# Audio tower layer on eight cores: the prologue's loads, matmuls and weight splits in another order

## The chip, the cores and the metric

One Trainium2 chip, all 8 of its cores. The 32 batches are shared out four to a core, every core holds every weight, and nothing passes between cores. The metric is the device time in microseconds (us) of the slowest core.

## The reference

```python
h = gelu(X[:, 1:] @ W1 + X[:, :1] @ W2 + b)                  # per batch: 255 tokens x 256, exact gelu
h = h + attn(layernorm(h))    # 16 heads of 64: softmax(q k^T / 8 + bias[bucket(k - q), head]) v, then @ o_w^T
h = h + ffn(layernorm(h))     # 768 wide: (silu(x wg^T) * (x wu^T)) @ wd^T; wg, wu, wd are int32 times 1/127
```

Inputs and output are float32: x is 32 x 256 x 256, the q, k, v weights together 3072 x 256.

## The kernel before

**Split arithmetic.** A float32 operand is used as a high part rounded to fp32r (a copy) and a low part (original minus high); a product takes three matmuls, high-high, high-low and low-high (`split_mm`, its matmul is L477). So each weight has to be split before use. The weights come in 22 pieces: 0 and 1 are the first half of the query weights, 2 and 3 the first half of the key weights, 4 and 5 the first half of the value weights, 6 to 11 the second halves in the same order, 12 to 15 the output projection, 16 to 21 the integer weights of the feed-forward part. Pieces arrive in ten loads (0, 1, 2: first halves of q, k, v; 3, 4, 5: second halves; 6: output projection; 7, 8, 9: gate, up, down). A high part is an ACT copy (`piece_high`, L817), for integer pieces a Pool copy (L429); a low part is a DVE subtraction (`piece_low`, L1014 and L1016), for pieces 12 to 15 a Pool subtraction (L387). Semaphores count pieces in order: one for high parts, one for DVE's low parts.

**Prologue.** SP issues the loads of w2, w1, the tokens of batches 0 to 3 and weight loads 0 to 2, waits until the bias rows are stored (`rel_stored`), then issues bias windows 0 to 7 (eight loads of 384 KB, read back from DRAM) between the weight loads 3 to 9. ACT issues four small loads (readout, b_row, emb, one_hot) and, at L982, the store of the bias rows. PE runs 16 warm-up matmuls on a constant tile (`keep_warm`, L518), the readout product (L485, L486), the bias-row product of `emb_sb` and `hot_sb` (L790), then the tokens of batch 0 (split, L477 and L507), of batches 1 to 3 (plain float32, L502 and L507), the transposes of the first layer norm of batch 0 (L526) between the two tiles of batch 2, and `queries_keys(0, 0)`. ACT applies gelu (L833), splits w1 and the pieces 0 to 5, loads the Exp table (L993). DVE does the low parts, the layer norm statistics and the first normalisation (L1048). Pool makes constants, the high part of batch 0's tokens (L382) and the inverse root (L392).

**Steps.** Then 32 steps follow, G = 8 * batch + head pair, software-pipelined in one order written out by hand for each engine (`step` on PE, ACT, DVE and Pool). In step G, PE makes q and k of pair G+1 (L477), probabilities times values of pair G-2 (L590), the projection of pair G-3 (L477), the scores of pair G (L561), the transposes of pair G-1's probabilities (L578). DVE adds the bias and takes the row extreme (L1085), makes low parts of q, k (L1061), transposed probabilities (L1093) and values (L1069), inverts sums (L1099), adds up heads (L1121, L1123). ACT does the exponentials (L861), high parts (L847, L854, L868) and moves heads (L873). Pool scales the probabilities (L409), splits the heads (L415, L417) and normalises for all layer norms but the first and the last (L399). The feed-forward part of batch i-1 lies between the steps of batch i. The tables `HI_AT`, `LO_AT`, `POOL_LO_AT` and `INT_HI_AT` say after which step an engine splits which of the pieces 6 to 21. The value matmuls of batch 0 that need pieces 10 and 11, `values(0, 2)` and `values(0, 3)`, are late in steps 2 and 3.

## Time and profile before

| | |
|---|---|
| time of the slowest core, median of 3 runs | 269.63 us (268.84 to 271.06) |
| the profiled execution's own time | 269.96 us |
| its span on the slowest core (core 1) | 267.8 us |
| spans of its eight cores | 263.1 to 267.8 us |
| PE, DVE, ACT, Pool busy, share of the span | 91%, 78%, 68%, 57% |

Times in views count from the start of the span. The own time is 2.2 us above the span: what lies around it. PEclk is the granted TensorE clock, as a share of full speed.

### The profile page before, as it was taken

What the parts mean: (1) busy time and instruction counts of PE and PEld (TensorE: products, weight loads), DVE (VectorE), ACT (ScalarE), POOL (GpSimd) and SP (SyncE); (2) the same over time, 40 slices, a digit from 0 to 9 for tenths busy, and PEclk for the clock granted to TensorE, in tenths of its full rate; (3) what the DMA queues carried; (4) which work ended last, traced back from release to release, by engine and by line L of the source; (5) the groups of instructions that cost most, each with busy time, mean ns of one, the idle gap of its engine ahead of it and who ended that gap; (6) DMA issues with size and microseconds to landing.
All of it is one profiled execution on the core that took longest, in us unless ns stands there. A gap on an engine that the chain in (4) does not pass through costs nothing.

```text
span 267.8 us, 6181 instructions; the slowest of 8 cores (263.1 to 267.8 us)
## 1 busy us (share of the span) xinstructions
PE 243.5 (91%) x2262; PEld 222.2 (83%) x2262; DVE 210.1 (78%) x635; ACT 180.9 (68%) x499; POOL 152.2 (57%) x194
## 2 busy tenths in 40 slices
PE   8695797997879979999999999999999999888893
PEld 5395686997768868999999998999999999778793
DVE  0334569989889999988977999989778999877562
ACT  2127488687868877778877577888775788874061
POOL 4110023898758556985754669857445676573142
PEclk9779597999999999999999999999999999999998
DMA  4849999400000000000000100000001000000001
GB/s 125 237 141 209 211 280 329 175 2 0 0 4 1 2 1 2 0 2 4 0 2 0 41 1 4 0 2 0 2 4 40 1 2 2 0 4 0 21 21 44
DMA packets 8938, 12.85 MB, mean 48 GB/s; under 512 B 925, under 2 KB 6346, under 8 KB 8906
## 3 DMA queue, kind: packets, MB, share of 16 engines
q1 hardware_dynamic: 8504, 12.32, 16.7%
q8 instruction: 20, 0.33, 0.5%
q10 hardware_dynamic: 402, 0.11, 0.2%
q14 instruction: 12, 0.10, 0.1%
HBM read 11.34 MB, written 1.08 MB: 46 GB/s over the span
## 4 chain that ended last, share of the span: by engine, by line
PE 62%; DVE 17%; ACT 10%; issue 5%; DMA 3%; POOL 1%; ACTq 1%; POOLq 0%; DVEq 0%
PE ps L477 37%; PE ps L561 8%; PE ps L590 8%; ACT prob L861 5%; PE ps L578 4%; DVE prob L1085 4%; DMA hot_sb<-one_hot 3%; DVE pT L1093 2%; PE ps L502 2%; DVE qk L1061 2%; ACT qk L847 1%; DVE heads L1121 1%; PE ps L526 1%; DVE v L1069 1%; ACT pT L868 1%
## 5 line engine op out<-in xcount | busy, mean ns | idle before, releaser
L409 POOL TENSOR_TENSOR prob<-prob,inv 128x510 f32<-128x510 f32 x63 | 64.3, 1037 | 59.7 <-DVE inv L1099 59.4
L861 ACT ACTIVATE prob<-prob,neg_top 128x255 f32<-128x255 f32 x128 | 63.5, 501 | 9.6 <-DVE neg_top L1085 9.6
L868 ACT ACTIVATE pT<-ps 128x512 fp32r<-128x512 f32 x64 | 34.8, 596 | 32.2 <-PE ps L578 32.2
L477 PE MATMUL ps<-xnT,wqk_hi 128*128 128x256 f32 x256 | 48.5, 288 | 3.1 <-DVE wqk_lo L1014 2.7
L1085 DVE CUSTOM_DVE_ANT_0 prob<-ps,bias 128x255 f32<-128x255 f32 x128 | 47.3, 420 | 4.7 <-PE ps L561 3.8
L590 PE MATMUL ps<-pT,v 128*128 128x256 f32 x256 | 39.3, 291 | 8.9 <-DVE pT L1093 8.5
L477 PEld LDWEIGHTS ps<-xnT,wqk_hi 128*128 128x128 f32 x256 | 39.8, 190 | 5.5 <-issue 3.0
L590 PEld LDWEIGHTS ps<-pT,v 128*128 128x128 f32 x256 | 34.0, 191 | 11.8 <-DVE pT L1093 10.1
L1093 DVE TENSOR_TENSOR pT<-ps,pT 128x512 fp32r<-128x512 f32 x64 | 41.6, 684 | 0.1
L477 PE MATMUL ps<-xnT,wqk_lo 128*128 128x256 f32 x128 | 35.9, 281 | 0.0
L561 PE MATMUL ps<-qk 64*128 64x256 f32 x384 | 32.7, 305 | 1.5 <-DVE qk L1061 1.5
L561 PEld LDWEIGHTS ps<-qk 64*128 64x128 f32 x384 | 25.9, 194 | 5.9 <-issue 2.0
L477 PE MATMUL ps<-wo_hi,oT 128*128 128x256 f32 x128 | 28.1, 282 | 0.8 <-DVE oT L1113 0.8
L1061 DVE TENSOR_TENSOR qk<-ps,qk 128x512 fp32r<-128x512 f32 x32 | 21.8, 683 | 4.9 <-ACT qk L847 4.9
L477 PE MATMUL ps<-wv_hi,xnT 128*128 128x512 f32 x64 | 24.7, 427 | 0.3 <-DVE neg_top L1085 0.3
L861 ACT ACTIVATION_READ_ACCUMULATOR prob<-prob,neg_top 128x1 f32 x128 | 24.4, 191 | 0.0
L417 POOL TENSOR_TENSOR oT<-heads,oT 128x256 fp32r<-128x256 f32 x31 | 22.9, 739 | 2.5
L477 PEld LDWEIGHTS ps<-xnT,wqk_lo 128*128 128x128 f32 x128 | 24.2, 189 | 0.0
L477 PEld LDWEIGHTS ps<-wo_hi,oT 128*128 128x128 f32 x128 | 22.0, 190 | 1.1 <-DVE oT L1113 1.0
L873 ACT ACTIVATE moved<-ps 128x512 f32<-128x512 f32 x32 | 19.1, 597 | 4.8 <-PE ps L590 4.3
L578 PE MATMUL ps<-ident,prob 64*128 64x64 f32 x512 | 21.6, 224 | 0.4 <-POOL prob L409 0.4
L415 POOL CAST oT<-heads 128x256 fp32r<-128x256 f32 x31 | 12.3, 398 | 15.2 <-DVE heads L1123 14.9
(121 smaller groups left out, 478.7 us busy)
## 6 DMA issues: line engine op xcount, KB each, us to landing
...
xt<-x_cols SPq DMA_DIRECT2D x4, 256.0 KB, 7.5
...
wd_raw<-w_down SPq DMA_DIRECT2D x1, 768.0 KB, 14.6
```

What stands on the lines that cost most here:

```text
L409: pool.tensor_tensor(pr, pr, by, ALU.mult).then_inc(prob_done, 1)
L417: pool.tensor_tensor(oT[:, g % 2, 1, :], heads[:], oT[:, g % 2, 0, :].bitcast(F32), ALU.subtract).then_inc(o_lo, 1)
L477: mm = pe.matmul(dst, lhs(a, k), rhs(b, k), start=(start and n == 0), stop=(stop and n == last), skip_group_check=skip)
L561: mm = pe.matmul(ps[:, bank_s[hh], t * T:(t + 1) * T], qk[r, g % 2, a, t * P:(t + 1) * P], qk[r, g % 2, b, T:2 * T], start=(n == 0), stop= ...
L578: mm = pe.transpose(ps[:, bank_t[half], c:c + DH], prob[r, g % 2, hh, t, k * P:(k + 1) * P], ident[r, r])
L590: mm = pe.matmul(ps[:, bank_a, hh * T:(hh + 1) * T], v[:, k, g, hh * P:(hh + 1) * P], pT[:, hh, b, k, :], start=(b == 0 and k == 0 and hh ...
L861: ex = act.activation(pr, pr, ACT.Exp, bias=neg_top[:, g % 2, hh, t:t + 1], scale=-1.0, accum_out=total[:, g % 2, hh, t:t + 1])
L868: act.activation(transposed(0, half), transposed_in(half), ACT.Copy).then_inc(pT_hi, 1)
L873: act.activation(moved[:], ps[:, bank_a, :], ACT.Copy).then_inc(o_moved, 1)
L1061: dve.tensor_tensor(qk[:, g % 2, 1], ps[:, bank_qk, :], qk[:, g % 2, 0].bitcast(F32), ALU.subtract).then_inc(qk_lo, 1)
L1085: ins = dve.tensor_tensor_reduce(prob[:, g % 2, hh, t, 0:S], ps[:, bank_s[hh], t * T:t * T + S], falling(2 * g + hh, WINDOW - 1 - b0), 1.0 ...
L1093: dve.tensor_tensor(transposed(1, half), transposed_in(half), transposed(0, half).bitcast(F32), ALU.subtract).then_inc(pT_lo, 1)
```

## The change

- SP's first loads go out in another order (w1, tokens of batch 0, one_hot, w2, then weight loads 0 to 2 in turn with the tokens of batches 1 to 3); one_hot moves from ACT's queue to SP's. Behind the wait for the bias rows the loads run 4, 3, 6, 5 instead of 3, 4, 5, 6 between the bias windows.
- PE does the bias-row product ahead of the readout product, the transposes ahead of batch 2's tokens and `queries_keys(0, 0)` ahead of batch 3's. The warm-up matmuls inside the prologue go from 4 + 4 to 3 + 3 + 6 + 3 + 3. ACT and DVE follow that order.
- Each piece has a semaphore of its own for its high and its low part. Pool takes over pieces 3 and 5 whole, and the low parts of 8 and 9. The tables place the pieces 6 to 21 in other steps, and `values(0, 2)` and `values(0, 3)` come one step later.
- Pool computes minus the mean (one 128 x 2 operation per layer norm) and normalises by an addition and a multiplication instead of a subtraction and a multiplication.

```diff
-        QK_FIRST, V_FIRST, QK_ALL, V_ALL = 4, 6, 10, 12
+        Q_FIRST, K_FIRST, V_FIRST, Q_REST, K_REST, V_REST = (0, 1), (2, 3), (4, 5), (6, 7), (8, 9), (10, 11)
+        WO_FIRST = 12
         integer_pieces = [n for n, p in enumerate(pieces) if p[3]]
-        FIRST_INT = min(integer_pieces)
-        POOL_PIECES = tuple(range(V_ALL, FIRST_INT))
-        def dve_count(n):
-            return n + 1 - sum(k <= n for k in POOL_PIECES)
-        def pool_count(n):
-            return sum(k <= n for k in POOL_PIECES)
-        HI_AT = {0: (6, 7, 8,), 1: (9, 10, 11,), 2: (12, 13,), 4: (14, 15,)}
-        LO_AT = {0: (6, 7,), 1: (8, 9, 10,), 2: (11,), 4: (16,), 5: (17,), 6: (18,), 7: (19,), 8: (20,),
-                 9: (21,)}
-        POOL_LO_AT = {2: (12,), 3: (13,), 5: (14,), 7: (15,)}
-        INT_HI_AT = {3: (16,), 4: (17,), 5: (18,), 6: (19,), 7: (20,), 8: (21,)}
+        HI_AT = {0: (8, 9), 1: (6, 7), 2: (12, 10, 11), 3: (13,), 4: (14,), 5: (15,)}
+        POOL_HI_AT = {3: (16, 17), 5: (18, 19), 6: (20,), 7: (21,)}
+        LO_AT = {1: (6,), 2: (7,), 3: (10, 11), 4: (16,), 5: (17,), 6: (18,), 7: (19,), 8: (20,), 9: (21,)}
+        POOL_LO_AT = {0: (8,), 1: (9,), 2: (12,), 4: (13,), 6: (14,), 7: (15,)}
+        SQUARES_AT = {5: (16,), 6: (17,), 7: (18,), 8: (19,), 9: (20,), 10: (21,)}
...
-        piece_hi = sem("piece_hi")
-        int_hi = sem("int_hi")
-        piece_lo = sem("piece_lo")
-        wo_piece_lo = sem("wo_piece_lo")
+        piece_hi = [sem(f"piece_hi{n}") for n in range(len(pieces))]
+        piece_lo = [sem(f"piece_lo{n}") for n in range(len(pieces))]
...
+                sp.dma_start(w1[:], tok_w[0:D, :].rearrange("(k p) n -> p k n", p=P)).then_inc(w1_in, 16)
+                load_x(0)
+                sp.dma_start(hot_sb[:], one_hot).then_inc(hot_in, 16)
                 sp.dma_start(w2[:], tok_w[D:2 * D, :].rearrange("(k p) n -> p k n", p=P)).then_inc(r_in, 16)
-                sp.dma_start(w1[:], tok_w[0:D, :].rearrange("(k p) n -> p k n", p=P)).then_inc(w1_in, 16)
-                for batch in range(B):
-                    load_x(batch)
-                for j in range(3):
-                    load_weights(j)
+                load_weights(0)
+                load_x(1)
+                load_weights(1)
+                load_x(2)
+                load_weights(2)
+                load_x(3)
                 sp.wait_ge(rel_stored, 16)
                 load_bias(0)
-                load_weights(3)
                 load_weights(4)
                 load_bias(1)
-                load_weights(5)
+                load_weights(3)
                 load_weights(6)
                 load_bias(2)
+                load_weights(5)
                 load_bias(3)
                 load_weights(7)
                 load_bias(4)
...
+                def piece_high(n):
+                    loaded, hi, _, _, j, _ = pieces[n]
+                    pool.wait_ge(piece_in[j], 16)
+                    pool.tensor_copy(hi, loaded).then_inc(piece_hi[n], 1)
                 def piece_low(n):
                     loaded, hi, lo, _, _, _ = pieces[n]
-                    pool.wait_ge(piece_hi, n + 1)
-                    pool.tensor_tensor(lo, loaded, hi.bitcast(F32), ALU.subtract).then_inc(wo_piece_lo, 1)
+                    pool.wait_ge(piece_hi[n], 1)
+                    pool.tensor_tensor(lo, loaded, hi.bitcast(F32), ALU.subtract).then_inc(piece_lo[n], 1)
...
                 def layer_rstd(n, batch):
                     pool.wait_ge(ln_eps[n], count(1, batch))
+                    if (n, batch) not in ((0, 0), (1, B - 1)):
+                        pool.tensor_scalar(minus_mean[:, n, :], mean_var[:, n, :, 0], -1.0, None, ALU.mult
+                                           ).then_inc(ln_minus_mean[n], 1)
                     pool.tensor_tensor(rstd[:, n, :], var_eps[:, n, :], minus_half[:], ALU.pow
                                        ).then_inc(ln_rstd[n], 1)
                 def normalise(n, batch):
                     pool.wait_ge(ln_rstd[n], count(1, batch))
+                    pool.wait_ge(ln_minus_mean[n], batch + n)
                     src = token_tile(batch)
                     for t in range(TT):
-                        ins = pool.tensor_scalar(normed[:, t, :], src[:, t, :], mean_var[:, n, t, 0:1],
-                                                 rstd[:, n, t:t + 1], ALU.subtract, ALU.mult)
+                        ins = pool.tensor_scalar(normed[:, t, :], src[:, t, :], minus_mean[:, n, t:t + 1],
+                                                 rstd[:, n, t:t + 1], ALU.add, ALU.mult)
                     ins.then_inc(ln_done[n], 1)
...
+                for n in (K_FIRST[1], V_FIRST[1]):
+                    piece_high(n)
+                    piece_low(n)
...
                     for n in POOL_LO_AT.get(G, ()):
                         piece_low(n)
-                    for n in INT_HI_AT.get(G, ()):
-                        integer_high(n)
+                    for n in POOL_HI_AT.get(G, ()):
+                        piece_high(n)
...
-                def keep_warm(n, width=D):
+                def keep_warm(n, width=D, bank=bank_qk):
                     for _ in range(n):
-                        pe.matmul(ps[:, bank_qk, 0:width], warm[:, 0:P], warm[:, 0:width],
+                        pe.matmul(ps[:, bank, 0:width], warm[:, 0:P], warm[:, 0:width],
                                   start=True, stop=True)
...
-                    if batch == 0 and g % 4 == 0:
-                        pe.wait_ge(piece_lo, QK_ALL if g else QK_FIRST)
                     for j in range(2):
+                        if batch == 0 and g % 4 == 0:
+                            for n in ((Q_FIRST, K_FIRST), (Q_REST, K_REST))[g // 4][j]:
+                                pe.wait_ge(piece_lo[n], 1)
...
                     if batch == 0 and n % 2 == 0:
-                        pe.wait_ge(piece_lo, V_ALL if n else V_FIRST)
+                        for m in V_REST if n else V_FIRST:
+                            pe.wait_ge(piece_lo[m], 1)
...
-                    if batch == 0 and g == 0:
-                        pe.wait_ge(wo_piece_lo, pool_count(V_ALL))
-                    elif batch == 0 and g % 2 == 0:
-                        pe.wait_ge(wo_piece_lo, pool_count(V_ALL + g // 2))
+                    if batch == 0 and g % 2 == 0:
+                        pe.wait_ge(piece_lo[WO_FIRST + g // 2], 1)
...
                     def late():
-                        if G == 2:
+                        if G == 3:
                             pe.wait_ge(v_lo, count(4, 0, 1))
                             values(0, 2)
-                        if G == 3:
+                        if G == 4:
                             pe.wait_ge(v_lo, count(4, 0, 2))
                             values(0, 3)
...
                 pe.wait_ge(warm_set, 1)
                 keep_warm(WARM_UP)
+                pe.wait_ge(hot_in, 32)
+                pe.matmul(ps[0:H, bank_s[0], 0:REL], emb_sb[:], hot_sb[:], start=True, stop=True
+                          ).then_inc(rel_mm, 1)
+                keep_warm(3)
                 pe.wait_ge(r_in, 48)
                 pe.wait_ge(consts, 9)
                 readouts()
-                pe.wait_ge(hot_in, 32)
-                pe.matmul(ps[0:H, bank_s[0], 0:REL], emb_sb[:], hot_sb[:], start=True, stop=True
-                          ).then_inc(rel_mm, 1)
-                keep_warm(4)
+                keep_warm(3)
                 tokens(0)
-                keep_warm(4)
+                keep_warm(6)
                 tokens(1)
-                tokens(2, [0])
                 norm_transposed(0, 0)
-                tokens(2, [1])
+                keep_warm(3)
+                tokens(2)
+                queries_keys(0, 0)
+                keep_warm(3, bank=bank_f)
                 tokens(3)
-                queries_keys(0, 0)
                 run(partial(step, True), 0, BRANCH_AT)
...
-                    if G == 3:
+                    if G == 4:
                         values_hi(0, 2)
...
-                    if G == 4:
+                    if G == 5:
                         values_hi(0, 3)
...
-                    for n in LO_AT.get(G - 1, ()):
-                        if n >= FIRST_INT:
-                            sum_lo(n)
+                    for n in SQUARES_AT.get(G, ()):
+                        sum_lo(n)
                     for n in HI_AT.get(G, ()):
                         piece_high(n)
...
+                act.dma_start(emb_sb[:], emb).then_inc(hot_in, 16)
                 act.dma_start(rt[:], readout.rearrange("(k p) n -> p k n", p=P)).then_inc(r_in, 16)
                 act.dma_start(b_row[:], tok_b.rearrange("(a n) -> a n", a=1)).then_inc(r_in, 16)
-                act.dma_start(emb_sb[:], emb).then_inc(hot_in, 16)
-                act.dma_start(hot_sb[:], one_hot).then_inc(hot_in, 16)
                 act.wait_ge(consts, 3)
                 act.activation(table[:, 0:1], table[:, 1:2], ACT.Gelu).then_inc(table_set, 1)
-                readouts_high()
                 w1_high()
                 act.wait_ge(rel_out, 1)
                 act.dma_start(rel_dram[:, 0:REL], rel_sb).then_inc(rel_stored, 16)
+                readouts_high()
                 gelu(0)
+                piece_high(0)
+                piece_high(1)
                 gelu(1)
-                piece_high(0)
                 norm_hi(0, 0)
-                piece_high(1)
+                piece_high(2)
                 gelu(2)
+                queries_keys_hi(0, 0)
+                piece_high(4)
                 gelu(3)
-                piece_high(2)
-                piece_high(3)
                 act.wait_ge(table_set, 1)
                 act.activation(table[:, 0:1], table[:, 1:2], ACT.Exp).then_inc(table_set, 1)
-                queries_keys_hi(0, 0)
-                piece_high(4)
-                piece_high(5)
                 run(step)
...
-                    if G == 3:
+                    if G == 4:
                         values_lo(0, 2)
...
-                    if G == 4:
+                    if G == 5:
                         values_lo(0, 3)
...
-                dve.wait_ge(r_hi, 1)
-                dve.tensor_tensor(r_rows[R_LO:R_LO + B, :], ps[0:B, bank_t[0], 0:D],
-                                  r_rows[0:B, :].bitcast(F32), ALU.subtract).then_inc(r_lo, 1)
                 dve.wait_ge(w1_split_hi, 1)
                 dve.tensor_tensor(w1_lo[:], w1[:], w1_hi[:].bitcast(F32), ALU.subtract
                                   ).then_inc(w1_split_lo, 1)
                                   ).then_inc(rel_out, 1)
                 x_low(0)
                 x_low(1)
+                dve.wait_ge(r_hi, 1)
+                dve.tensor_tensor(r_rows[R_LO:R_LO + B, :], ps[0:B, bank_t[0], 0:D],
+                                  r_rows[0:B, :].bitcast(F32), ALU.subtract).then_inc(r_lo, 1)
                 layer_sums(0, 0, gelu_done)
                 layer_var(0, 0)
+                piece_low(0)
                 normalise(0, 0)
-                piece_low(0)
+                piece_low(1)
                 norm_lo(0, 0)
-                piece_low(1)
                 piece_low(2)
-                piece_low(3)
                 queries_keys_lo(0, 0)
                 piece_low(4)
-                piece_low(5)
                 run(step)
```

## Rows read from the trace of the kernel before

**Rows 1.** Page: busy time of each engine, core 1
```profile
PE 243.5 (91%) x2262; PEld 222.2 (83%) x2262; DVE 210.1 (78%) x635; ACT 180.9 (68%) x499; POOL 152.2 (57%) x194
```

**Rows 2.** Stretches, core 1: busy (x count) of each engine, PEclk, DMA share, GB/s
```profile
20.00:40.00 20.00, 15.44 (x105) 12.86 (x103) 10.89 (x25) 13.21 (x30) 2.07 (x2) 0.83 0.97 232
40.00:60.00 20.00, 18.00 (x169) 16.40 (x170) 18.22 (x56) 15.92 (x44) 14.10 (x16) 0.91 0.52 173
60.00:80.00 20.00, 15.85 (x170) 14.49 (x172) 17.66 (x49) 15.34 (x43) 15.06 (x18) 1.00 0.00 1
...
120.00:140.00 20.00, 20.00 (x215) 19.05 (x212) 17.12 (x55) 16.11 (x47) 12.17 (x17) 1.00 0.01 2
```

**Rows 3.** Cores: span and mean granted TensorE clock
```profile
core 1: 267.8 us, clock 0.965
core 2: 263.1 us, clock 0.984
```

**Rows 4.** Chain of waits, core 1: start, length, what
```profile
2.27 7.22 DMA hot_sb<-one_hot
...
9.53 1.45 PE ps L790 x2
...
23.01 0.66 ACT xt L833 x2
...
24.22 1.30 DVE wqk_lo L1014 x2
...
25.66 1.75 PE ps L477 x12
...
28.89 1.65 PE ps L561 x12
```

**Rows 5.** Timeline of the prologue, core 1: start, length, engine, line
```profile
4.89 1.85 PE L485 MATMUL ps<-w,rt 128*4 128x256 f32 x4
...
12.18 0.55 PE L477 MATMUL ps<-w_hi,x_hi 128*128 128x256 f32 x1
...
15.30 1.05 PE L518 MATMUL ps<-warm 128*128 128x256 f32 x4
...
16.70 0.37 SPq L328 DMA_DIRECT2D bias<-bias_rows  x1
...
18.45 1.03 PE L502 MATMUL ps<-w,xt 128*128 128x256 f32 x4
...
20.70 0.69 DVE L1055 TENSOR_TENSOR xnT<-ps,xnT 128x512 fp32r<-128x512 f32 x1
```

**Rows 6.** Timeline of PE, core 1: scores of steps 1 and 8
```profile
38.64 0.96 PE L561 MATMUL ps<-qk 64*128 64x256 f32 x12
...
85.42 0.98 PE L561 MATMUL ps<-qk 64*128 64x256 f32 x12
```

**Rows 7.** DMA issues, core 1: KB each, median us from issue to landing
```profile
xt<-x_cols SPq DMA_DIRECT2D x4, 256.0 KB, 7.5
...
w<-tok_w SPq DMA_DIRECT2D x2, 256.0 KB, 3.5
```

**Rows 8.** Chain of waits, core 2: start, length, what
```profile
2.22 5.81 DMA hot_sb<-one_hot
...
22.66 2.85 PE ps L477 x12
```

**Rows 9.** Timeline of PE, core 2: scores of step 8
```profile
80.76 0.98 PE L561 MATMUL ps<-qk 64*128 64x256 f32 x12
```

**Rows 10.** Bias window issued at 22.48 us, core 1
```profile
DMA to landing us min/median/max: 16.6/16.6/16.6
```

**Rows 11.** Low half of wo, core 1: ns min/median/max, first and last start
```profile
L387 POOL TENSOR_TENSOR wo_lo<-wo_raw,wo_hi x4: 1282/1647/2012, 47.6 to 79.5; 128x512 fp32r<-128x512 f32 x4
```

**Rows 12.** Low half of wg, core 1: ns min/median/max, first and last start
```profile
L1014 DVE TENSOR_TENSOR wg_lo<-wg_raw,wg_hi x2: 1073/1363/1653, 58.8 to 64.8; 128x768 fp32r<-128x768 int32 x2
```

**Rows 13.** Groups of Pool, core 1
```profile
L399 POOL TENSOR_SCALAR normed<-xt,mean_var,rstd 128x256 f32<-128x256 f32 x12 | 14.6, 1225 | 0.3
```

19 lines of the change are left out of this document (7 added, 12 removed).

## The prediction, made before the result was known

> **What bounds the kernel now.** I read four views in this order. The page's first line puts PE at 91% of the span [rows 1], and the stretches say where the rest lies: from 120 us PE is busy 20.00 of 20 us, while between 20 and 80 us it is busy 15.4, 18.0 and 15.9 of 20 [rows 2]. So the steps of batches 1 to 3 run at PE's own pace, and time can only be won before about step 12. In 20 to 40 us the DMA engines are busy 0.97 of the time and DVE only 10.9 us; in 40 to 80 us DVE is the busy one with 18.2 and 17.7 us and DMA fades. Third, the chain of waits: it begins with a DMA, the 7.22 us of one_hot, then comes the bias-row product [rows 4]; the tokens of batch 0 start at 12.18 us [rows 5]. Nearer step 0 the reader is to see a detour. The low half of the normalised tokens, xnT, is ready at 20.70 + 0.69 = 21.4 us [rows 5], but `queries_keys(0, 0)`, which needs it, starts at 25.66 us [rows 4]: ACT does gelu(3) first at 23.01 us, because it stands ahead of the key pieces in its order, gelu(3) needs the tokens of batch 3, and only then come the copies and DVE's low halves at 24.22 us. Fourth, the cores: the same work takes 267.8 us on core 1 and 263.1 us on core 2 [rows 3]. Their scores of step 8 lie at 85.42 and 80.76 us [rows 6, 9], 4.7 us apart, as much as the spans. The whole difference is made before step 8.
>
> The profiled execution took 269.96 us, 2.2 us over its span and 0.3 us over the median of 269.63 us. I work in positions on core 1, then correct for the core that will be the slowest.
>
> **Part 1, up to the tokens of batch 0 (12.18 us).** The order becomes: one_hot lands, bias-row product, 3 warm-ups, w2 lands, readout product, 3 warm-ups, tokens. w2 goes from first to fourth on SP; SP issues one load every 0.4 to 0.5 us [rows 5], so it is issued near 2.2 us. The trace has no fourth load of that kind. The first two took 3.5 us to land, the token loads behind them 7.5 us [rows 7]; a load of the saturated stretch took 16.6 us [rows 10]. That gives a landing at 5.7, 9.7 or 18.8 us. I take 9.0, near the token loads, whose place it takes. Then the readout product: 1.85 us for its first four passes [rows 5] and some 0.7 for the other two, and 3 warm-ups at 1.05/4 each: 9.0 + 2.6 + 0.8 = 12.4 us. So part 1 brings nothing, +0.2 us, with ends of -1.3 us (one_hot and w2 at 3.5 us, then the 1.45 us product [rows 4] sets the pace) and +6 us, if w2 lands 5 us later than a token load. What hides the readout product today is the wait for one_hot; that cover goes, which is why an earlier one_hot alone does not help.
>
> By the Trainium skill, *DMA: Bandwidth & Descriptors*, section Queues, rings and completion order, each DMA engine takes turns between the queues that have work. On ACT's own queue one_hot took turns with SP's loads; on SP's it stands behind 512 KB. By that rule its landing could be no better than now, in place of two to three us earlier; the bias rows would then be stored no earlier.
>
> **Part 2, tokens to the scores of step 0 (12.2 to 28.9 us, 16.7 us).** New order on PE, from 12.2: tokens(0) as now 3.1 us to 15.3; 6 warm-ups at 0.26 us, 16.9; tokens(1), two tiles of 1.03 us [rows 5], 19.0; transposes 0.5, 19.5; 3 warm-ups at full clock 0.4; tokens(2) 2.1, 22.0; `queries_keys(0, 0)` 1.75 us [rows 4], 23.7; 3 warm-ups and tokens(3) 2.5, 26.2; scores. Beside it: ACT's copy and DVE's low half of xnT (0.6 + 0.7) end at 20.8, hidden by tokens(2); the key pieces no longer stand behind gelu(3), since ACT does pieces 0, 1, 2 and DVE 0, 1, 2 by then, and Pool piece 3 (a copy under 0.9 us and a low half of 1.3 to 2.0 us [rows 11]) between 17.8 and 20.7. The copies of q and k and their low halves (1.4 us) end at 25.1, under tokens(3). So scores at 26.2 instead of 28.9: **-2.7 us**. Of this the ten additional warm-ups cost 1.5 to 2.6 us. If Pool's piece 3 were late the cover is tokens(2), 1.3 us. Ends: -4.5 (tokens at full clock) and 0.
>
> **Part 3, step 0.** From the scores of step 0 to those of step 1 it takes 38.64 - 28.89 = 9.75 us on core 1 [rows 4, 6], with PE at half clock for much of it: PEclk is 0.83 over 20 to 40 us [rows 2]. PE's own work there is scores 0.96 us, two value products and two of q and k at about 1.4 us each at full clock, transposes 0.7: 7.3 us, and I add 0.7 for the wait for the low halves of q and k: 8.0 us. PE is without a gap from 12 us on, where today it idles from 22.9 to 25.6 us, so I expect full clock (2.4 GHz) here: **-1.7 us**. Ends: 0 (the clock falls all the same) and -2.4.
>
> **Part 4, steps 1 to 8 (46.8 us on core 1 [rows 6]).** DVE's low halves in steps 0, 1, 2, 3 were 2, 3, 1, 0 and become 0, 1, 1, 2, ACT's copies 3, 3, 2, 0 become 2, 2, 3, 1. DVE is the pace here. A low half is 0.65 us [rows 4]: -2 of them before the scores of step 2, and +2 in step 3, where the wait moves too: `values(0, 2)` stands late in step 3 and wants pieces 10 and 11, the last of which DVE makes right before it adds the bias of step 3. PE waits up to 0.7 us there, and the projection and the scores of step 4 are queued behind it. The value low halves move by one step, no more and no less work. Pool's new low halves of 8 and 9 lie in steps 0 and 1, where Pool is idle but for 2 us; in step 3 it has two casts, about 1.7 us, beside 3.2 us of other work in a step of 6 to 7 us. I charge **-0.8 us**, by DVE's rows; ends -3 (also no half clock in 40 to 60 us, PEclk 0.91 there [rows 2]) and +3 (each step 0.4 us longer).
>
> **Part 5, at nothing.** The loads behind the bias rows: SP waits until 16.70 us today [rows 5] with the DMA engines idle before it; with the row product first this is up to 3 us earlier, and with it all of pieces 6 to 21. No engine waits for them now. What needs cover is load 5, moved behind load 6 and bias window 2. One semaphore per piece replaces counts with the same meaning: a few waits more on PE, 0. Pool's normalisation by addition: 12 instructions of 1.22 us [rows 13]. It may get faster by all of that or stay; PE is full where they lie [rows 2], so either is 0. The additional 128 x 2 operation costs Pool under 0.75 us each; without PE's cover it would delay a transposition by that.
>
> **The sum.** +0.2 - 2.7 - 1.7 - 0.8 = -5.0 us on core 1, step 8 at 80.4 us, where core 2 has it today [rows 9]. But core 2 gains less, since it did not lose the 1.46 us on one_hot [rows 4, 8] nor as much to the clock; and another core will be the unlucky one. I put 1 us back: -4.0 us. From the median that is 269.63 - 4.0 = **265.7 us**, from the profiled own time 266.0. Its own range is 264 to 266.9.
>
> **Rivals.**
> *A, the prologue's gain is lost again by late weights.* ACT's copies stand in a fixed order: in step 2 piece 12 and then 10 and 11, and moving the heads is queued behind them. Load 5 is the seventh load after the bias rows, 3.7 MB in. The one at this place today, bias window 2, landed at 22.48 + 16.6 = 39.1 us [rows 10]. The new step 2 reaches those copies near 38 to 39 us. If the bias rows are stored no earlier (the DMA engines are emptied no earlier either), ACT and behind it DVE and PE wait 1 to 3 us. For it: DMA at 0.97 in 20 to 40 us [rows 2]. Against it: no weight was waited for so far. -4 + 2 = 267.6 us, within 1%.
> *B, the clock stays up.* If PE keeps full clock also in the tokens and in steps 1 to 3, part 2 and 4 give their ends, half of 1.8 and 2.2 us more: 263.5 us. For it: at half clock `queries_keys(0, 0)` took 2.85 us on core 2 [rows 8] against 1.75 us. Against it: PE will still idle from 4.9 us until one_hot lands.
> *C, slower: Pool and DVE get in each other's way.* Pool's low half takes 1.28 or 2.01 us, DVE's of wg 1.07 or 1.65 us [rows 11, 12]: 0.6 to 0.7 us more when the two run together. The change puts four more subtractions and two casts on Pool. If each of some 13 pieces of steps 0 to 8 pays 0.6 us on DVE, which is the pace there, that is 8 us; it decides from 5 us on. 269.6 - 4 + 7 = 272.6 us. Against it: most of these pairs already meet today.
> By the Trainium skill, *SBUF — State Buffer*, section Who interferes with whom, a DVE instruction with two SBUF inputs contends with a Pool instruction that reads SBUF. The two levels in the rows agree with it, and it speaks against moving pieces to Pool.
> *D, the change does not do what it says*: one_hot lands no earlier and w2 late, part 1 costs 3 us: 268.7 us, within 1%.
>
> **How the numbers follow.** Chances: forecast 0.50, A 0.22, B 0.10, C 0.08, D 0.10. A measurement of this kernel can tell about 1%, 2.7 us, from no change. Faster by over 1% (under 266.9) is the forecast and B: 0.60. Within 1% is A and D: 0.32. Slower is C: 0.08. The range, 262.5 to 269.2 us, holds all but C and the edges.
>
> **What would show it.** In the new profile: tokens(0) near 12.4 us, `queries_keys(0, 0)` near 22, scores of step 0 near 26.2, step 1 near 34.2, step 8 near 80.4 us; PEclk 1.0 over 20 to 36 us; the first bias window issued near 14 us; ACT not waiting for wv_raw; Pool's normalisation shorter or not with no wait of PE changed. It is wrong if w2 lands after 12 us, if pieces are waited for in step 2, or if steps 1 to 8 take over 48 us.

## The result, and the profile after

The changed kernel takes 271.7 us (median of 20 runs) beside 269.85 us for the kernel before on the same chips (20 runs). The ratio is 1.007, with a 95% interval of 1.0049 to 1.0091. So it is slower by 0.7%, within 1%, and 2.5 us above the top of the range. The profiled execution has spans from 264.4 to 269.5 us, with core 0 the slowest. The view of the cores after (span, mean granted TensorE clock):

```profile
core 0: 269.5 us, clock 0.994
core 1: 266.8 us, clock 0.974
core 2: 264.4 us, clock 0.981
```

On the page, PE's own busy time is what it was [rows 1], and Pool has 12 instructions more:

```profile
PE 243.4 (90%) x2272; PEld 221.3 (82%) x2272; DVE 212.2 (79%) x631; ACT 180.1 (67%) x497; POOL 154.3 (57%) x206
```

The page says little more, so I went by positions: where tokens(0) and the scores of steps 0 to 8 start on PE, in the timelines of all eight cores. Each number below is a mean over the eight cores (the prediction worked on core 1 alone), in us. E5, E9 and the others are the experiments further down. The last column is the median time. In some executions, whatever the kernel, the cores of a die run at a lower clock; they are left out of all ratios, and of the times given for E10, E11 and E15.

| | tokens(0) | scores 0 | 0→1 | 1→2 | 2→3 | 3→4 | 4→5 | 5→6 | 6→7 | 7→8 | scores 8 | time |
|---|---|---|---|---|---|---|---|---|---|---|---|---|
| before | 11.30 | 28.01 | 9.26 | 6.38 | 7.11 | 6.06 | 6.38 | 6.07 | 7.55 | 6.63 | 83.45 | 269.85 |
| after | 12.12 | 26.47 | 10.20 | 4.76 | 7.09 | 9.22 | 6.30 | 6.63 | 8.21 | 6.56 | 85.45 | 271.7 |
| E1 | 12.07 | 26.62 | 8.10 | 4.88 | 7.10 | 8.63 | 6.32 | 6.52 | 7.95 | 6.60 | 82.73 | 269.03 |
| E3 | 11.64 | 24.71 | 10.23 | 5.01 | 6.93 | 8.84 | 6.31 | 6.56 | 8.08 | 6.58 | 83.24 | 269.81 |
| E5 | 12.21 | 26.70 | 8.11 | 6.13 | 7.19 | 6.06 | 6.32 | 6.58 | 7.35 | 6.63 | 81.07 | 265.79 |
| E6 | 10.80 | 26.23 | 12.82 | 5.69 | 6.56 | 9.23 | 6.55 | 6.57 | 8.08 | 6.58 | 88.31 | 274.79 |
| E8 | 12.62 | 25.92 | 8.11 | 6.01 | 7.69 | 6.06 | 6.36 | 6.58 | 7.35 | 6.63 | 80.69 | 265.01 |
| E9 | 10.30 | 22.17 | 8.10 | 6.10 | 7.28 | 6.06 | 6.33 | 6.58 | 7.35 | 6.63 | 76.61 | 262.34 |
| E13 | 12.60 | 27.13 | 10.20 | 4.70 | 7.09 | 8.07 | 6.06 | 6.47 | 7.82 | 6.63 | 84.17 | 269.06 |

The scores of step 8 come 2.0 us later than before and the time is 1.9 us longer, so the whole difference is again made before step 8. The prologue gains 1.5 us up to the scores of step 0 and step 1 gains 1.6 us. Step 0 loses 0.9, step 3 loses 3.2, and steps 5 and 6 together lose 1.2 us. Steps 1 to 8 take 48.8 us (46.2 before). The chain of waits of the slowest core, core 0, shows each place (start, length, what):

```profile
1.74 5.44 DMA hot_sb<-one_hot
...
7.23 1.88 PE ps L791 x2
...
10.04 1.80 PE ps L489 x4
...
19.39 2.03 DVE normed L1047 x2
...
28.17 0.91 PE ps L567 x12
...
34.11 0.53 ACT wqk_hi L823
...
34.70 1.28 POOL wqk_lo L389
35.98 2.00 POOL prob L415 x2
...
38.03 0.47 PE ps L584 x8
...
49.87 1.17 DVE wv_lo L1013
...
52.18 1.09 DVE wv_lo L1013
...
53.40 4.61 PE ps L481 x18
```

**Step 0.** PE's own work of step 0 ends near 35.7 us. It then waits for the probabilities of pair 0, and Pool has not begun them. By the code, the low half of piece 8 stands ahead of `normalise_probs(0)` in Pool's order. It wants the high part, which ACT copies only at 34.11 us. The waits of core 0 between 30 and 60 us (engine, line, what it waited for: us in total, times, longest) name it at the top, and further down the wait of step 3:

```profile
POOL wqk_lo L389 <- ACT wqk_hi L823: 11.1, 1, 11.1
...
PE ps L481 <- DVE wv_lo L1013: 2.0, 1, 2.0
```

On PE (timeline, core 0; in brackets the idle time before and what ended it):

```profile
37.12 0.47 PE L584 MATMUL ps<-ident,prob 64*128 64x64 f32 x8 [1.37 <-POOL prob L415]
```

**Step 3.** The timelines of Pool, DVE and PE on core 0 (start, length). Pool:

```profile
50.66 2.06 POOL L384 CAST wg_hi<-wg_raw 128x768 fp32r<-128x768 int32 x2
```

DVE:

```profile
49.87 1.39 DVE L1013 TENSOR_TENSOR wv_lo<-wv_raw,wv_hi 128x512 fp32r<-128x512 f32 x1
52.18 1.07 DVE L1013 TENSOR_TENSOR wv_lo<-wv_raw,wv_hi 128x512 fp32r<-128x512 f32 x1
```

PE:

```profile
49.28 0.28 PE L481 MATMUL ps<-wo_lo,oT 128*128 128x256 f32 x1
...
53.40 0.48 PE L481 MATMUL ps<-wv_hi,xnT 128*128 128x512 f32 x1 [1.96 <-DVE wv_lo L1013]
...
55.94 0.63 PE L481 MATMUL ps<-xnT,wqk_hi 128*128 128x256 f32 x2
56.36 0.41 PE L481 MATMUL ps<-xnT,wqk_lo 128*128 128x256 f32 x1
```

DVE's two low halves of the value weights lie beside Pool's two casts. They take 1.39 and 1.07 us, where E10 below has 0.69 us for the second. PE idles 1.96 us. From 54.4 us on one matmul of 256 columns takes 0.41 us, where it took 0.28 us before the wait. The granted clock, which is 1.00 over 50 to 53 us, is 0.73 over 53 to 56 us, so part of the time goes by at 1.2 GHz instead of 2.4. So it is on six of the eight cores (9.6 us from the scores of step 3 to those of step 4). On cores 1 and 4 PE idles the same 1.96 us, the matmuls behind it keep their pace, and the step takes 8.06 us.

**Prologue.** Core 0 against core 2, both in the changed kernel. Timeline of PE, core 0:

```profile
7.23 1.88 PE L791 MATMUL ps<-hot_sb,emb_sb 32*16 32x511 f32 x2 [2.27 <-DMA hot_sb<-one_hot]
...
13.52 0.41 PE L481 MATMUL ps<-w_hi,x_hi 128*128 128x256 f32 x1
```

Timeline of PE, core 2:

```profile
5.35 1.09 PE L791 MATMUL ps<-hot_sb,emb_sb 32*16 32x511 f32 x2 [0.39 <-DMA hot_sb<-one_hot]
...
7.46 1.03 PE L489 MATMUL ps<-w,rt 128*4 128x256 f32 x4 [0.47 <-DMA w<-tok_w]
...
9.39 0.28 PE L481 MATMUL ps<-w_hi,x_hi 128*128 128x256 f32 x1
```

Core 0 idles 2.27 us, and everything up to the end of tokens(0) then runs at about half pace. Core 2 idles 0.39 us and runs at full pace: the same product takes 1.09 us, and tokens(0) starts 4.1 us earlier. The 16 warm-up matmuls ahead of the wait took 3.78 us on both cores, about 0.24 us each, which is half pace too. On cores 3, 5 and 7 the bias-row product still takes 1.02 to 1.03 us behind a wait of 1.8 to 2.0 us, and only the readout passes behind it are slow (1.70 to 1.87 us). On the slowest core one_hot landed at 1.74 + 5.44 = 7.18 us, before at 9.49 us [rows 4].

**First layer norm.** The chain has DVE's first normalisation at 2.03 us. Pool makes piece 3 beside it, and PE idles before the transposes (timelines of Pool and PE, core 0):

```profile
19.31 0.61 POOL L384 CAST wqk_hi<-wqk_raw 128x512 fp32r<-128x512 f32 x1
...
20.00 1.27 POOL L389 TENSOR_TENSOR wqk_lo<-wqk_raw,wqk_hi 128x512 fp32r<-128x512 f32 x1
```

```profile
21.47 0.66 PE L530 MATMUL ps<-ident,normed 128*128 128x128 f32 x4 [1.96 <-DVE normed L1047]
```

**Step 6.** From the scores of step 6 to those of step 7 it takes 7.8 us on five cores and 8.9 us on cores 2, 3 and 6; with the old tables (E5) 7.35 us on every core. Timelines of DVE and PE, core 3 of the changed kernel:

```profile
71.53 1.82 DVE L1013 TENSOR_TENSOR wu_lo<-wu_raw,wu_hi 128x768 fp32r<-128x768 int32 x1
```

```profile
74.30 0.94 PE L517 MATMUL ps<-ident 128*128 128x128 f32 x6 [0.68 <-DVE heads L1122]
...
76.99 1.22 PE L596 MATMUL ps<-pT,v 128*128 128x256 f32 x4 [1.29 <-DVE pT L1092]
```

DVE's low half of piece 18 now lies beside Pool's low half of piece 14 and its cast of piece 20. It takes 1.82 us (E5, beside one cast: 1.35), and DVE adds up the heads behind it, for which PE waits 0.68 us (E5: 0.20). Behind the wait of 1.29 us that every core has, the four products then take 1.22 us on cores 2, 3 and 6, and 0.73 to 0.75 us on the others.

**Pool's addition.** The tile of normalised tokens after 50 us, core 0 (ns minimum, median, maximum; first and last start), took 1225 ns before [rows 13]:

```profile
L405 POOL TENSOR_SCALAR normed<-xt,minus_mean,rstd x12: 554/558/560, 58.1 to 215.1; 128x256 f32<-128x256 f32 x12
```

### The profile page after: what moved, and what is told of

It reads as the page before. It is cut to its first block, busy times and chain, and to the rows that moved or that the text cites. A ratio compares the mean times of both kernels' runs of the same rounds, so it can differ in the third digit from the quotient of the medians.

```text
span 269.5 us, 6214 instructions; the slowest of 8 cores (264.4 to 269.5 us)
## 1 busy us (share of the span) xinstructions
PE 243.4 (90%) x2272; PEld 221.3 (82%) x2272; DVE 212.2 (79%) x631; ACT 180.1 (67%) x497; POOL 154.3 (57%) x206
## 4 chain that ended last, share of the span: by engine, by line
PE 54%; DVE 22%; ACT 9%; issue 8%; POOL 3%; DMA 2%; SPq 0%; POOLq 0%; DVEq 0%
PE ps L481 33%; PE ps L567 6%; PE ps L596 6%; ACT prob L867 5%; DVE prob L1084 5%; PE ps L584 3%; DVE pT L1092 3%; DMA hot_sb<-one_hot 2%; DVE heads L1120 2%; DVE stats L1029 2%; DVE qk L1060 2%; PE ps L530 1%; PE ps L506 1%; POOL prob L415 1%; ACT qk L853 1%
## 5 line engine op out<-in xcount | busy, mean ns | idle before, releaser
L481 PE MATMUL ps<-xnT,wqk_hi 128*128 128x256 f32 x256 | 49.1, 290 | 0.9 <-DVE qk L1060 0.6
L567 PE MATMUL ps<-qk 64*128 64x256 f32 x384 | 31.4, 296 | 0.0
L567 PEld LDWEIGHTS ps<-qk 64*128 64x128 f32 x384 | 24.7, 185 | 4.3 <-issue 0.2
L481 PE MATMUL ps<-wv_hi,xnT 128*128 128x512 f32 x64 | 24.0, 416 | 2.3 <-DVE wv_lo L1013 2.0
L584 PEld LDWEIGHTS ps<-ident,prob 64*128 64x128 f32 x512 | 20.1, 139 | 3.3 <-POOL prob L415 1.7
```

What stands on the lines that cost most here:

```text
L481: mm = pe.matmul(dst, lhs(a, k), rhs(b, k), start=(start and n == 0), stop=(stop and n == last), skip_group_check=skip)
L567: mm = pe.matmul(ps[:, bank_s[hh], t * T:(t + 1) * T], qk[r, g % 2, a, t * P:(t + 1) * P], qk[r, g % 2, b, T:2 * T], start=(n == 0), stop= ...
L584: mm = pe.transpose(ps[:, bank_t[half], c:c + DH], prob[r, g % 2, hh, t, k * P:(k + 1) * P], ident[r, r])
```

## The experiments

Ratios are against the kernel before, run on the same chip, with the 95% interval; positions are means over eight cores. All edits are on the changed kernel unless said otherwise.

**E1, the low half of piece 8 behind the probabilities of step 0.**

```diff
-        POOL_LO_AT = {0: (8,), 1: (9,), 2: (12,), 4: (13,), 6: (14,), 7: (15,)}
+        POOL_LO_AT = {1: (8, 9,), 2: (12,), 4: (13,), 6: (14,), 7: (15,)}
```

> The changed kernel with one entry moved: Pool makes the low half of piece 8 in step 1 behind the scaling of the probabilities of pair 0, not in step 0 ahead of it. Theory (Pool's queue): in the changed kernel Pool waits for ACT's copy of piece 8 before it can scale the first probabilities, and PE's transposes and the scores of step 1 wait behind it; steps 0 to 1 fall from 10.2 us on every core to 7.3 to 8 us, and the time falls by 1 to 2.5 us, to a ratio of 0.997 to 1.003 against the kernel before. Rival (the stretch of 10.2 us is set by ACT's table load and the value copies): it stays at 10 us and the ratio at 1.007.

0.9964 (0.9934 to 0.9993), 269.03 us. Step 0→1 takes 8.10 us instead of 10.20. Timeline of Pool, core 0 of E1:

```profile
30.26 1.04 POOL L415 TENSOR_TENSOR prob<-prob,inv 128x510 f32<-128x510 f32 x1 [8.08 <-DVE inv L1098]
31.72 1.04 POOL L415 TENSOR_TENSOR prob<-prob,inv 128x510 f32<-128x510 f32 x1 [0.42 <-DVE inv L1098]
33.33 2.53 POOL L389 TENSOR_TENSOR wqk_lo<-wqk_raw,wqk_hi 128x512 fp32r<-128x512 f32 x2 [0.57 <-ACT wqk_hi L823]
```

Now the probabilities come at 30.26 us and the low half waits behind them without anyone waiting for it. One place in Pool's order was worth 2.1 us of step 0 and 2.7 us of the time. In the mean 0.6 us of the latter is step 3, where only three cores of this execution lose the pace and not six.

**E2, the value low halves one step earlier.**

```diff
-        LO_AT = {1: (6,), 2: (7,), 3: (10, 11), 4: (16,), ...
+        LO_AT = {1: (6,), 2: (7, 10, 11), 4: (16,), ...
```

> The changed kernel with DVE's low halves of pieces 10 and 11 at the end of step 2, not in step 3; values(0, 2) stays in step 3. Theory: PE's wait for piece 11 in step 3 (1.9 us on core 0), and the half clock that follows it on six of eight cores, go; steps 3 to 4 fall from 9.2 us (mean) to 6.5 to 7, steps 2 to 3 rise by 0.7 to 1.4; ratio 1.000 (0.997 to 1.003). Rival (the wait only moves to step 2, where DVE is full too): steps 2 to 3 rise by as much as steps 3 to 4 fall, ratio 1.007.

1.0108 (1.0059 to 1.0157), 272.37 us. Step 3→4 shrinks to 6.92 us, but 2→3 grows from 7.09 to 10.48. Timeline of DVE, core 3 of E2:

```profile
45.89 2.45 DVE L1013 TENSOR_TENSOR wv_lo<-wv_raw,wv_hi 128x512 fp32r<-128x512 f32 x2
```

The two low halves take 2.45 us there too; Pool's low half of piece 12 and its splitting of the heads lie beside them. In step 2 they stand ahead of the probabilities on DVE, and PE idled 3.84 us for the transposed ones. The wait had only been moved, and grew by it: 3.4 us more in step 2 against 2.3 us less in step 3. The mechanism of step 3 stayed open by this run; E10 and E13 look at it again.

**E3, Pool's pieces 3 and 5 behind the first normalisation.**

```diff
                 layer_rstd(0, 0)
+                pool.wait_ge(ln_done[0], 1)
                 for n in (K_FIRST[1], V_FIRST[1]):
```

> The changed kernel with one wait more: Pool begins pieces 3 and 5 only when DVE's first normalisation is done. Theory (Pool's copy and subtraction hold up DVE): the two normalisations take 0.75 us together as in the kernel before, not 2.0, and the transposes come 1.2 us earlier after the tokens of batch 0; then Pool's piece 3 is ready 1.5 to 2 us later, still under the tokens of batch 2, so the scores of step 0 come 1.0 us earlier and the time falls by 0.5 to 1 us. Rival: the normalisation is slow for another reason and stays at 2.0 us, or queries_keys(0, 0) now waits for Pool and nothing is gained: ratio 1.007 or above.

1.001 (0.9983 to 1.0036), 269.81 us. From tokens(0) to the scores of step 0 it takes 13.07 us instead of 14.35, and the scores of step 8 come 2.2 us earlier. Of that 0.5 us is an earlier tokens(0), which the edit does not touch, and 0.4 us is step 3. The tile of normalised tokens, core 0, first the changed kernel, then E3:

```profile
L1047 DVE TENSOR_SCALAR normed<-xt,mean_var,rstd x2: 675/1052/1428, 19.4 to 20.0; 128x256 f32<-128x256 f32 x2
```

```profile
L1048 DVE TENSOR_SCALAR normed<-xt,mean_var,rstd x2: 409/412/414, 17.3 to 17.6; 128x256 f32<-128x256 f32 x2
```

Beside Pool's cast and low half one tile takes 1.43 us instead of 0.41. It lies on the chain.

**E4, the edits of E1, E2 and E3 together.**

> The changed kernel with the three edits of the other kernels of this call together. Theory: their gains add, since they lie in different stretches: 3.5 to 6 us below the changed kernel, ratio 0.985 to 0.994 against the kernel before. Rival (DVE is the pace of steps 1 to 8 whatever is moved): less than 2 us below the changed kernel, ratio 1.000 or above.

0.9957 (0.9936 to 0.9978), 268.92 us: step 0→1 8.10, 2→3 10.40, 3→4 6.98 us. E1's gain stays. Of E3's, 1.1 us of earlier scores of step 0 is left; E2 takes 3.3 us in step 2 and gives 2.2 us in step 3. In all 2.8 us below the changed kernel, where 3.5 to 6 were expected.

**E5, the new prologue with the step tables, value products and loads 3 to 6 of before.**

```diff
-        HI_AT = {0: (8, 9), 1: (6, 7), 2: (12, 10, 11), 3: (13,), 4: (14,), 5: (15,)}
-        POOL_HI_AT = {3: (16, 17), 5: (18, 19), 6: (20,), 7: (21,)}
-        LO_AT = {1: (6,), 2: (7,), 3: (10, 11), 4: (16,), ...
-        POOL_LO_AT = {0: (8,), 1: (9,), 2: (12,), 4: (13,), 6: (14,), 7: (15,)}
+        HI_AT = {0: (6, 7, 8), 1: (9, 10, 11), 2: (12, 13), 4: (14, 15)}
+        POOL_HI_AT = {3: (16,), 4: (17,), 5: (18,), 6: (19,), 7: (20,), 8: (21,)}
+        LO_AT = {0: (6, 7), 1: (8, 9, 10), 2: (11,), 4: (16,), ...
+        POOL_LO_AT = {2: (12,), 3: (13,), 5: (14,), 7: (15,)}
...
```

> The changed kernel with the part for steps 0 to 9 put back as before: the tables for pieces 6 to 21, values(0, 2) and values(0, 3) in steps 2 and 3, weight loads 3 to 6 in the old order. Theory (the change loses in the steps what it wins in the prologue): the scores of step 0 come at 26.5 us (mean) as in the changed kernel, steps 0 to 1 take 8 us, and the rest as before (6.3, 7.1, 6.1, 6.4, 6, 7.5, 6.6), so step 8 at 80.5 us against 83.5 before, ratio 0.989 (0.985 to 0.993). Rival (the earlier start is given back whatever the tables say, since DVE is the pace): step 8 at 83 us or later, ratio 0.998 or above.

0.9829 (0.9762 to 0.9896), 265.79 us. By the medians the new tables, with the places of the value products and loads that go with them, cost 5.9 us of time, and the rest of the change gives 4.1 us (2.8 to 6.4 by the interval). Both places of loss are gone, 8.11 and 6.06 us. What the tables give is step 1→2 (4.76 against 6.13 us).

**E6, the prologue of before with the new tables** (orders of SP, ACT, DVE, PE and Pool before step 0 as in the kernel before).

> The changed kernel with the prologue put back as before (first loads, order of PE, ACT and DVE up to step 0, pieces 3 and 5 on ACT and DVE); tables, loads behind the bias rows and the place of the values as changed. Theory: the steps lose about 3.5 us against before, scores of step 0 at 28.0 us as before, steps 0 to 1 at 10.2, steps 3 to 4 at 8 to 9.6, step 8 at 87 us, ratio 1.013 (1.009 to 1.017). Rival (steps are slow only because the new prologue runs into them too early): ratio 1.003 or below.

1.0166 (1.0096 to 1.0236), 274.79 us. This is the other half of E5: the tables alone lose, 5.9 us against E7, which has the same prologue and semaphores and the old tables. Step 0→1 is longest here (12.82 us), step 3→4 is 9.23 us as in the changed kernel. The scores of step 0 were expected at 28.0 us as before and come at 26.23: from tokens(0) to them it takes 15.4 us, where the kernel before has 16.7 us on every core, with the same order. Timeline of PE, core 3 of E6:

```profile
21.23 0.40 PE L474 MATMUL ps<-xnT,wqk_hi 128*128 128x256 f32 x2
...
24.08 0.47 PE L474 MATMUL ps<-xnT,wqk_hi 128*128 128x256 f32 x2 [1.99 <-DVE wqk_lo L1007]
```

The q half of `queries_keys(0, 0)` no longer waits for the key pieces; only the k half does. In the kernel before all twelve matmuls start behind that wait [rows 4]. That is the semaphore per piece.

**E7, only a semaphore per piece and Pool's addition** (all orders of before).

> The kernel before in every order, with only a semaphore per piece, the product that reads q waiting for q's pieces alone, and Pool's normalisation by addition. Theory: Pool's normalisation takes 0.55 us a tile in place of 1.22, Pool is not the pace anywhere, the time does not move, ratio 0.998 to 1.002. Rival (Pool's shorter occupation frees DVE in step 4 and in the feed-forward steps): ratio 0.995 or below.

0.9953 (0.9923 to 0.9983), 268.93 us. By the interval the semaphores and the addition together are worth 0.5 to 2.1 us. E15 below has the same ratio with unchanged mean positions, so I take less than that as shown: they don't make the changed kernel slower. The expected ratio was 0.998 to 1.002.

**E8, E5 with the wait of E3.**

> The new prologue with the old steps, and Pool beginning piece 3 only when the first normalisation is done. Theory: scores of step 0 at 24.9 us (1.6 us earlier, as that wait alone brought 1.8 us), steps as in the run with the old steps, step 8 at 79 us, ratio 0.983 (0.978 to 0.988), faster than both kernels. Rival: pieces 5 and 4 on Pool now come late for the first values, steps 0 to 1 take 9.5 us and the gain is gone.

0.9814 (0.9746 to 0.9882), 265.01 us; the interval overlaps that of E5. The scores of step 0 were expected at 24.9 us and come at 25.92. From tokens(0) to the scores of step 0 takes 13.30 us, against 14.49 in E5.

**E9, E8 with more warm-up matmuls ahead of one_hot.**

```diff
-        WARM_UP = 16
+        WARM_UP = 26
```

> The kernel of e8 with 26 warm-up matmuls at the start in place of 16, so that PE is busy until one_hot lands near 7 us. Theory (the tokens of batch 0 start late not because w2 is late but because the bias-row product, the readout product and the tokens run at half clock behind PE's idle stretch from 4.9 us): granted clock stays at full, tokens(0) starts at 10 us (12.6 in e8), scores of step 0 at 22.5 to 24 us, ratio 0.972 (0.967 to 0.977). Rival (w2's landing sets it): tokens(0) stays above 12 us and the ratio at 0.981.

0.9738 (0.9676 to 0.98), 262.34 us, the lowest ratio of all; its interval touches that of E8, and the positions tell them apart. Timeline of PE, core 0 of E9:

```profile
7.02 1.15 PE L792 MATMUL ps<-hot_sb,emb_sb 32*16 32x511 f32 x2
...
8.65 1.03 PE L490 MATMUL ps<-w,rt 128*4 128x256 f32 x4
...
10.59 0.28 PE L482 MATMUL ps<-w_hi,x_hi 128*128 128x256 f32 x1
...
22.45 0.98 PE L568 MATMUL ps<-qk 64*128 64x256 f32 x12
```

The bias-row product starts near where it did in the changed kernel (7.23 us), so hardly any of the gain is an earlier load. But it takes 1.15 us instead of 1.88, the first four readout passes 1.03 (1.80 on the chain of the changed kernel), and tokens(0) starts at 10.59 instead of 13.52 us. The scores of step 0 come at 22.17 us, 3.75 before E8's. The spans of its eight cores are within 1.1 us, 258.0 to 259.1.

**E10, Pool's two casts of step 3 apart.**

```diff
-        POOL_HI_AT = {3: (16, 17), 5: (18, 19), 6: (20,), 7: (21,)}
+        POOL_HI_AT = {3: (16,), 4: (17,), 5: (18, 19), 6: (20,), 7: (21,)}
```

> The changed kernel with Pool's two casts of the gate weights in steps 3 and 4, one each as before, not both in step 3. Theory (contention): one of DVE's two low halves of step 3, 1.39 and 1.07 us in the changed kernel, goes to 0.7 us, PE's wait before values(0, 2) shrinks by 0.4 to 0.7 us, steps 3 to 4 by as much or by more where the clock stays up; ratio 1.002 to 1.005 against 1.007. Rival (the wait is DVE's order, not contention): no change.

0.9953 (0.9918 to 0.9987), 268.90 us. Step 3→4 takes 7.68 us on every core instead of 9.22. Timeline of DVE, core 0 of E10:

```profile
50.23 1.39 DVE L1013 TENSOR_TENSOR wv_lo<-wv_raw,wv_hi 128x512 fp32r<-128x512 f32 x1
52.54 0.69 DVE L1013 TENSOR_TENSOR wv_lo<-wv_raw,wv_hi 128x512 fp32r<-128x512 f32 x1
```

The second low half, which no longer meets a cast, is back at 0.69 us, and PE idled 1.59 us. The first still meets one. The pace stays up behind this wait on every core.

**E11, PE busy in the wait of step 3.**

```diff
                             pe.wait_ge(v_lo, count(4, 0, 1))
+                            keep_busy(22, bank_f)
                             values(0, 2)
```

> The changed kernel with 22 small matmuls on PE just before values(0, 2) waits for piece 11 in step 3, into a bank that is free. They fill the wait and move nothing else. Theory: the half clock behind the wait goes on all cores, steps 3 to 4 take 8.1 us on every core (9.6 on six of eight in the changed kernel), mean 1.1 us less, ratio 1.003. Rival (the clock is set by the whole core's work, not by this wait): steps 3 to 4 stay at 9.6 on most cores.

272.51 and 273.36 us, without a ratio. Step 3→4 takes 10.98 us. The 44 passes lasted 5.2 us and overshot the 1.9 us wait by 3 us. So the run does not tell what the clock costs; E13 has fewer.

**E12, Pool normalises by subtraction again** (minus the mean still made).

```diff
-                        ins = pool.tensor_scalar(normed[:, t, :], src[:, t, :], minus_mean[:, n, t:t + 1],
-                                                 rstd[:, n, t:t + 1], ALU.add, ALU.mult)
+                        ins = pool.tensor_scalar(normed[:, t, :], src[:, t, :], mean_var[:, n, t, 0:1],
+                                                 rstd[:, n, t:t + 1], ALU.subtract, ALU.mult)
```

> The changed kernel with Pool normalising by subtraction again (the 128x2 product stays, unused). Theory: a tile takes 1.22 us again in place of 0.56, Pool's step 4 of each batch is longer by 1.3 to 2.7 us, but PE is full there: ratio as the changed kernel, 1.005 to 1.009. Rival (the addition is worth something, 0.5% as the run with the semaphores and the addition alone came out): ratio 1.010 or more.

1.0039 (1.0008 to 1.007), 271.32 us beside 271.7: the intervals overlap. A tile takes 1.29 us again. From the scores of step 0 to those of step 8 it takes 58.4 us, and 59.0 with the addition. So that Pool is 12 x 0.73 = 8.8 us less busy with the addition brings nothing up to there.

**E13, as E11 with 9 in place of 22.**

```diff
+                            keep_busy(9, bank_f)
```

> As e11 with 9 filling matmuls in place of 22, since the 22 took 4.9 us and outlasted the wait of 1.9 us by 3 us: 9 take 2.0 us. Theory (half clock behind the wait): steps 3 to 4 take 8.1 us on all eight cores, ratio 1.003. Rival: 9.6 us on most cores, ratio 1.007.

0.9968 (0.9949 to 0.9987), 269.06 us. Timeline of PE, core 0 of E13:

```profile
50.76 2.27 PE L517 MATMUL ps<-ident 128*128 128x128 f32 x18
52.80 0.47 PE L481 MATMUL ps<-wv_hi,xnT 128*128 128x512 f32 x1
...
54.86 0.28 PE L481 MATMUL ps<-xnT,wqk_lo 128*128 128x256 f32 x1
```

The 18 passes fill the wait and change nothing else, and the matmuls behind it take 0.28 us, not 0.41. Step 3→4 is 8.07 us on all eight cores, 1.15 us less in the mean. So that much of step 3 was pace alone. The time falls by more, 2.6 us: in the profiled executions the mean span of the eight cores goes from 267.4 to 266.4 us, the longest from 269.5 to 267.2 us. A loss of pace hits some cores and not others, and the time is that of the slowest.

**E14, the changed kernel with `WARM_UP = 26`.**

> The changed kernel with 26 warm-up matmuls at the start in place of 16, nothing else. Theory (half clock behind PE's wait for one_hot is what ate the earlier landing): tokens(0) at 10.3 us in place of 12.1, scores of step 0 at 23 us in place of 26.5, steps as in the changed kernel, ratio 0.993 to 0.996. Rival (the prologue of the changed kernel is held by Pool against DVE, so that an earlier start is not passed on): scores of step 0 at 25 us or later, ratio 1.001 or above.

0.9958 (0.993 to 0.9985), 268.8 us. Tokens(0) starts at 10.36 us (12.12), the scores of step 0 at 23.92 (26.47), those of step 8 at 82.86 (85.45). The gain of the warm-up doesn't need the tables of E9.

**E15, the kernel before with eight more warm-ups between its readout product and one_hot.**

```diff
                 readouts()
+                keep_warm(8)
                 pe.wait_ge(hot_in, 32)
```

> The kernel before with 8 warm-up matmuls between the readout product and the wait for one_hot, which is idle time of PE there (7.3 to 9.5 us on core 1). Theory: the clock stays up, the bias-row product and tokens(0) run at full clock, the scores of step 0 come 1.5 to 3 us earlier unless they wait for the key pieces behind gelu(3); ratio 0.990 to 0.996. Rival (the order of ACT, not the clock, sets step 0 in the kernel before): under 1 us, ratio 0.997 or above.

0.9953 (0.9916 to 0.9991), 268.72 us; the mean positions are those of before (scores 0 at 27.88, scores 8 at 83.34). One_hot landed at 10.3 us on core 1 in this execution, the eight matmuls lasted 1.2 us and left 2.0 us idle. So the wait was not filled there. On core 2 it was filled to its end (timeline of PE):

```profile
8.65 1.03 PE L791 MATMUL ps<-hot_sb,emb_sb 32*16 32x511 f32 x2
...
25.36 0.98 PE L561 MATMUL ps<-qk 64*128 64x256 f32 x12 [1.50 <-DVE qk L1062]
```

This core keeps the pace, with a granted clock of 1.00 from 8 to 25 us. Its scores of step 0 come 14.5 us after tokens(0) (16.7 us on every core of the kernel before), those of step 8 at 79.12 us, 4.2 us ahead of the mean. On core 6 a wait of 0.34 us was left, and its tokens(0) runs at half pace. So one core shows that the kernel before gains too where the wait is filled; for all eight it stays open. A ratio of 0.995 came without any change in mean position, so a difference of that size is not read from a ratio alone.

**E16, E9 without the wait of E3.**

> The kernel of e9 without Pool's wait for the first normalisation. Theory: with the clock up PE reaches the transposes early, so the 1.3 us that Pool's copy costs DVE's normalisation are on the path in full: scores of step 0 at 23.5 us in place of 22.2, ratio 0.979 against 0.974. Rival: the chain through the pieces is as long either way, scores of step 0 within 0.4 us of 22.2.

0.9815 (0.9765 to 0.9866), 265.43 us. The scores of step 0 come at 24.31 us, against 22.17 in E9. Counted from tokens(0) it is 13.7 us against 11.9: with PE at full pace Pool's piece 3 costs 1.9 us there.

## Why the prediction was wrong

It said 265.7 us and faster; the kernel takes 271.7 us. The sum of the parts was -5.0 us at the scores of step 8, and it came out at +2.0. One of the signs it had named for being wrong is there: steps 1 to 8 take 48.8 us, over 48.

**Part 1 (+0.2, measured +0.8).** The landing of w2 was guessed too late: it was waited for on core 2 only, 0.47 us, and landed there near 7.4 us, where I took 9.0. What cost was the wait for one_hot and the pace behind it. I charged the readout product at the 1.85 us of the row as if that were its length, and it is 1.03 us at full pace (E9). I left unpriced what the wait does to the pace. With it filled (E14 against the changed kernel) tokens(0) starts 1.8 us and the scores of step 0 2.6 us earlier.

The Trainium skill, *DMA: Bandwidth & Descriptors*, section Queues, rings and completion order, I had read as: behind 512 KB on SP's queue, one_hot lands no earlier than now. The trace disagrees with that reading: 7.18 us instead of 9.49 on the slowest core, 5.35 instead of 8.03 on core 2 [rows 8].

**Part 2 (-2.7, measured -2.4).** From tokens(0) to the scores of step 0 I had 14.0 us; it is 14.35. In the new order gelu(3) no longer stands ahead of the keys. But that the number is near is partly luck. Part 5's semaphores alone bring 1.3 us here with the old order (E6), so how much the new order brings by itself was not measured. And PE is not "without a gap from 12 us on": it idles 1.96 us before the transposes. The term would have been -3.6 but for Pool's piece 3, which I checked only for being late (cover 1.3 us) and not for what it does to DVE's normalisation beside it (1.3 us by E3).

**Part 3 (-1.7, measured +0.9).** This is the first step that failed. Part 4 says that the low halves of 8 and 9 lie "in steps 0 and 1, where Pool is idle but for 2 us". Pool is idle, but its queue is in order, and `normalise_probs(0)` is behind the new piece, which waits for ACT. The moved instruction's wait, not its length, sets the price: 10.20 us on every core, 8.10 without it (E1), where 8.0 had been forecast. The other part of the term was right: PE does run at full clock here (granted clock 1.00 over 28 to 38 us on core 0).

**Part 4 (-0.8, measured +2.6).** Step 1→2 gained 1.6 us, by fewer low halves on DVE, more than I had put down. Step 3 failed: I allowed PE to wait "up to 0.7 us" for piece 11. It waited 1.96 us, and then PE ran at half pace for a while on six cores. Those take 9.6 us for the step, the other two 8.06. With the wait filled, E13, all eight take 8.07. So the 3.2 us are the wait, 8.07 - 6.06 = 2.0 us, and 1.15 us of pace. Of the wait, 0.4 us goes when the second low half meets no cast (E10: 1.59 us idle, the pace stays up, 7.68 us on every core). The other 1.6 us are two low halves on DVE ahead of `values(0, 2)`, the first still 0.7 us longer beside a cast; the old tables have 6.06 us (E5). Steps 5 and 6 take 0.9 us more than with the old tables (14.84 against 13.93 us in E5). By the traces it is all step 6: 0.5 us of longer wait for the heads behind DVE's low half on every core, and 1.05 us of pace on three cores. No experiment takes that step apart.

**Part 5 (nothing).** Pool's addition halved its instruction and brought nothing up to step 8 (E12), as forecast. The loads behind the bias rows went out 1.0 us earlier (14.87 instead of 15.91 us, means over the cores), and no weight was waited for. But the semaphores do not replace "counts with the same meaning": the q half of `queries_keys(0, 0)` no longer waits for the key pieces, and with the old order that brings the scores of step 0 1.3 us closer to tokens(0) (E6). In E7, which has the old tables too, the scores of step 8 come at 83.4 us as before, so by then nothing of it is left.

**The rivals.** A, late weights, was not seen: its 267.6 us had the right verdict for a wrong reason. B, the clock, was tied to the wrong cause, an idle stretch that the change leaves in place. Its time was not reached with this change: with the wait filled and nothing else changed it takes 268.8 us (E14), where I gave 263.5 (half of 1.8 and 2.2 us more makes 263.7). E9's 262.3 us has the old tables and E3's wait as well. C, Pool and DVE in each other's way, is the kind that happened, though not spread over 13 pieces at 0.6 us: it decided at the first normalisation and in steps 3 and 6, where somebody waited. By the Trainium skill, *SBUF — State Buffer*, section Who interferes with whom, a DVE subtraction with both inputs in SBUF contends with a Pool instruction that reads SBUF; the rows agree, 0.69 against 1.39 and 1.07 us. D did not hold: one_hot landed earlier, and part 1 cost 0.8 us and not 3. What I had no rival for is an in-order queue held up by the wait of a moved instruction.
